# Two of VectorE's subtractions ahead of a sum and a product in the second layer's first attention

## The chip, the cores and the metric

The kernel runs on one core of a Trainium2 chip. The metric is device time in microseconds (us) of one execution; where several executions were timed, the median is given. The profile is of one execution on the same core; its times count from the start of its span.

The core has five engines that run side by side, each through its own list of instructions in order: TensorE (PE, matrix products; its weight loads are the rows PEld), VectorE (DVE), ScalarE (ACT), GpSimd (POOL) and SyncE (SP, which issues most transfers). They wait for one another by semaphores. SBUF is the memory on the core that all of them reach, PSUM the small memory in eight banks that TensorE writes and that DVE and ACT read.

## The reference, cut to what matters

Two transformer layers on `x` of 4 batches, 1024 tokens and 128 features. The first layer has a linear attention and a mixture of eight experts. The second layer, where the change lies, has an attention over 64 anchors in 16 heads and a gated feed-forward network:

```
h = layernorm(x) * (1 + ca) + sa
emb = h @ W_emb.T ; qk, v = split(emb)              # 16 heads of 64
attn = softmax(qk @ W_anchor.T * SCALE)             # over the 64 anchors: 1024 numbers a token
s = sum over tokens of attn ; recip = 1/s (0 where s is 0)
out = recip * (attn^T @ v)                          # over all tokens of a batch
out = attn @ out                                    # back to the tokens
x = x + ga * (out @ W_out.T + b_out)
h = layernorm(x) * (1 + cb) + sb
x = x + gb * ffn(h)
```

All arithmetic is float32. A product that has to be exact to float32 is made of three matrix products of rounded parts (F32R): each operand is split into a rounded high part and the remainder, `low = value - high`.

## The kernel before, in words

The second layer goes through the batches `b` = 0 to 3 one after the other. In a batch the tokens are eight tiles `t` = 0 to 7 of 128 tokens. For each tile the engines pass the work round like this:

- `h2_transposed` (PE, line 1653 by `transposes`): the normalized rows `hn` are transposed into a PSUM bank. ACT's `hT_attn` (line 725 by `from_psum`) copies the bank into `hTa[:, 0]`, rounded: the high part. DVE's `hT_attn` (line 1477) subtracts that from the bank and writes `hTa[:, 1]`: the low part. **This subtraction is what the change moves.** In batch 0 the rows come in four spans `s` of two tiles, so there are four of them: spans 2 and 3 feed tiles 4, 5 and 6, 7. In the later batches there are two.
- `logits(t)` (PE, lines 1657, 1660, 1661): six matrix products of `hTa` with the anchors into two PSUM banks.
- `neg_max(t)` (DVE): the largest logit of each head, negated (`nmax`, line 1491), its rounded part (`m`, line 1495, a cast) and its remainder (`m`, line 1496).
- `max_transposed(t)` (PE, line 1653), `maxT_out(t)` (ACT, line 716) and `shift(t)` (PE, line 1901) subtract the maximum from the logits in PSUM.
- the exponentials (ACT, line 987) go into `ring`, into one of two halves, by `t % 2`.
- `sums(t)` (DVE): the sum over the anchors (`lsum`, line 1506) and its reciprocal (`lrec`, line 1507). `scaled(t)` (DVE, line 1512): `ring` times `lrec`, a product over 128 x 1024 numbers. Tile 0 is scaled by POOL (line 675) instead.
- `gather(t)` (PE, line 1913) multiplies the tile's attention with `hn` and adds up over the tiles; `attn_transposed(t)` (PE, line 1653) transposes the attention into banks 0 and 1, from where ACT copies it to `attnT` (line 716).
- POOL adds each tile's attention to the running sum in `misc` (line 690, `pool_asum`). Between these additions it issues two indirect transfers each (line 642) that fetch the experts' results of the next batch. The exponentials of tile `t` write the half of `ring` that the addition of tile `t - 2` reads, and wait for it.

After tile 7 PE sums `misc` over its columns (line 2065, which waits for POOL's addition of tile 7), and from there DVE makes `srec` and `cmat`, PE the outputs, and the feed-forward network follows.

In batch 0 the preparation of the tiles is woven into this. `combine(0, s)` (DVE, lines 1438 to 1444 and the statistics at 1051 to 1056) adds up the first layer's two expert rows; POOL takes the inverse root (`rstd1`, line 649); `normalized("L1a", s, 0)` (DVE, line 1461) makes `hn`; POOL's `modulate` (lines 654 and 656) multiplies and adds the modulation; then come `h2_transposed` and the rest as above.

The transposed rows of spans 2 and 3 are put into bank 0, which `attn_transposed` uses too. So PE may not transpose the attention of tile 1 before DVE has subtracted span 2, nor that of tile 3 before span 3:

```
if b == 0 and h == 0 and t in (1, 3):
    pe.wait_ge(*dve_hTa.now(2 + t // 3, b))
```

Every engine works its own list strictly in order; the lists are the order in which the code is written, and no planner changes it. What stands behind a waiting instruction on its engine waits with it.

Of the kernel before, what the change touches and what calls it, by code (L numbers as in the profile page):

```python
# [122 lines left out]
def build(nc, ins, out):  # L123
    ctx = ExitStack()
    with ctx:
# [906 lines left out]
        def _(dve):  # L1032
# [5 lines left out]
            def settle(own, ins_):  # L1038
                chain = chains[own]
                chain[1] += 1  # L1040
                ins_.then_inc(chain[0], 1)
                dve.wait_ge(chain[0], chain[1])
# [443 lines left out]
            def neg_max(t, b):  # L1486
                dve.wait_ge(*pe_logits.now(t, b))
                k0, i = 2 + 2 * (t % 2), t % 2
                if t >= 2:
                    dve.wait_ge(*dve_max.now(t - 2, b))  # L1490
                settle(b, v.tensor_reduce(nmax[:, i, :], ps[:, k0:k0 + 2, :].rearrange("p k (h a) -> p (k h) a", a=A),  # L1491
                                          X, ALU.max, negate=True))
                if t >= 2:
                    dve.wait_ge(*pe_maxT.now(t - 2, b))
                settle(b, v.tensor_copy(m32[:, i, 0:H], nmax[:, i, :]))
                v.tensor_tensor(m32[:, i, H:2 * H], nmax[:, i, :], f(m32[:, i, 0:H]), ALU.subtract)\
                    .then_inc(*dve_max.raise_(t))
# [4 lines left out]
            def sums(t, b):  # L1502
                dve.wait_ge(*act_exp.now(t, b))
                if t == 1:
                    dve.wait_ge(*pool_attn0.now(0, b))
                settle(b, v.tensor_reduce(lsum[:, :], exponentials(t), X, ALU.add))  # L1506
                v.reciprocal(lrec[:, :], lsum[:, :]).then_inc(*dve_rec.raise_(t))
# [66 lines left out]
            for b in bs:  # L1574
# [9 lines left out]
                sums(1, b)  # L1584
                scaled(1, b)
                neg_max(3, b)
                sums(2, b)
                scaled(2, b)
                if b == 0:
                    hT_attn(2, 0)  # L1590
                    combine(0, 3)
                for t in range(4, T + 1):
                    if t < T:
                        neg_max(t, b)
                    if b == 0 and t == 4:
                        normalized("L1a", 3, 0)
                    sums(t - 1, b)
                    scaled(t - 1, b)
                    if b == 0 and t == 5:
                        hT_attn(3, 0)  # L1600

                dve.wait_ge(*pe_fin.now("s", b))
                v.tensor_scalar(srec[:, 0, :], ps[:, 5, 0:AC], TINY, None, ALU.is_ge)
# [537 lines left out]
```

## Time and profile before

| | us |
|---|---|
| median of three runs | 786.03 |
| lowest and highest | 785.18 and 786.83 |
| the profiled execution | 785.84 |
| its span (first to last instruction) | 784.1 |

The span holds 9644 instructions. PE is busy for 656.5 us (84% of it), DVE for 570.3 (73%), ACT for 400.9 (51%) and POOL for 271.5 (35%). Those shares are averages over the whole program; batch 0 of the second layer lies between about 300 and 440 us of it, and the change between 327 and 349 us.

In a timeline row stand the start, the duration, the engine, the line, the operation, the tile it writes and those it reads, the shape, how many equal ones are merged, and in brackets how long the engine had sat idle before it and what ended that. A duration runs from the start of an instruction to its end, and holds any time in which it stood on the engine and could not go on. In a row of the waits stand who waited for whom, the total in us, how often, and the longest.

### The profile page before, as it was taken

The page shows a single profiled execution, that of the slowest core. Times are in us where ns is not written, and L with a number is a line of the kernel's source. Part 1 is how long each engine was busy: PE and PEld are TensorE (multiplying, and loading weights), DVE is VectorE, ACT ScalarE, POOL GpSimd, SP SyncE. Part 2 cuts the span into 40 slices and gives each one's busy share as a digit, 9 for nine tenths or more (in the row PEclk, how much of TensorE's full clock was granted, in tenths as well). Part 3 has the DMA queues.
Part 4 walks back from the last instruction along what each step waited for, and adds up shares of the span by engine and source line. Part 5 has one row for each costly group of instructions (what it writes and reads, how often), then busy time and mean ns, then how long its engine had stood idle before and what let it go on. Part 6 is the DMA issues. An engine that isn't in the chain of part 4 may idle for free.

```text
span 784.1 us, 9644 instructions
## 1 busy us (share of the span) xinstructions
PE 656.5 (84%) x2985; PEld 474.0 (60%) x2985; DVE 570.3 (73%) x1443; ACT 400.9 (51%) x698; POOL 271.5 (35%) x227
## 2 busy tenths in 40 slices
PE   5577841199999995679989899999899899899897
PEld 3467731178888874345468656468555478556575
DVE  4988767568877746976977686976786866793763
ACT  3455443167777742325276444375444485452573
POOL 6346767400000016687202276202475220341100
PEclk9896655589999995889999999999999999999999
DMA  5631277778899721000000000000100000000000
GB/s 210 206 101 45 108 277 288 252 254 266 268 280 337 229 80 31 23 21 20 8 1 0 34 21 28 1 0 1 37 24 22 0 1 1 27 1 1 0 1 28
DMA packets 25780, 69.26 MB, mean 88 GB/s; under 512 B 5297, under 2 KB 8385, under 8 KB 24385
## 3 DMA queue, kind: packets, MB, share of 16 engines
q1 hardware_dynamic: 21632, 60.24, 22.3%
q0 software_dynamic: 4096, 8.40, 3.4%
q8 instruction: 25, 0.41, 0.2%
q14 instruction: 27, 0.21, 0.1%
HBM read 46.46 MB, written 22.16 MB: 88 GB/s over the span
## 4 chain that ended last, share of the span: by engine, by line
PE 61%; DVE 21%; issue 5%; ACT 4%; POOL 4%; DMA 3%; SPq 1%; DVEq 0%; ACTq 0%; POOLq 0%
PE ps L1657 15%; PE ps L1653 9%; PE ps L1659 8%; PE ps L1661 6%; PE ps L1660 6%; PE ps L1913 6%; DVE stats L1051 3%; POOL rows_by_expert L601 2%; PE ps L1901 2%; PE ps L1931 2%; DVE lsum L1506 2%; PE ps L1703 2%; DVE ring L1538 2%; DMA raw<-in_w 1%; DVE yb L1438 1%
## 5 line engine op out<-in xcount | busy, mean ns | idle before, releaser
L642 POOL DMA_INDIRECT yb<-y_by_expert,ypos x64 | 63.8, 997 | 158.3 <-DMA y_by_expert<-ysb 142.6
L1657 PE MATMUL ps<-hid,fh 128*128 128x512 f32 x256 | 103.3, 404 | 5.1 <-DVE hid L1522 5.1
L1659 PE MATMUL ps<-hid,fh 128*128 128x512 f32 x256 | 101.4, 396 | 0.0
L690 POOL TENSOR_TENSOR misc<-misc,ring 128x1024 f32<-128x1024 f32 x28 | 66.0, 2356 | 35.5 <-DVE ring L1512 30.4
L601 POOL DMA_INDIRECT rows_by_expert<-h,pos x64 | 68.9, 1076 | 25.3 <-issue 18.5
L1522 DVE TENSOR_TENSOR hid<-ring,hid 128x512 fp32r<-128x512 f32 x56 | 38.6, 689 | 41.3 <-ACT hid L930 39.7
L1657 PEld LDWEIGHTS ps<-hid,fh 128*128 128x128 f32 x256 | 48.1, 188 | 20.9 <-DVE hid L1522 10.4
L1913 PE MATMUL ps<-ring,hn 128*128 128x512 f32 x112 | 55.4, 617 | 5.0 <-DVE ring L1512 5.0
L1931 PE MATMUL ps<-attnT,cmat 128*128 128x512 f32 x128 | 56.9, 593 | 0.0
L987 ACT ACTIVATE ring<-ps 128x1024 f32<-128x1024 f32 x32 | 32.8, 1024 | 44.2 <-PE ps L1901 44.0
L1659 PEld LDWEIGHTS ps<-hid,fh 128*128 128x128 f32 x256 | 48.2, 188 | 10.5
L1491 DVE TENSOR_REDUCE nmax<-ps 128x16 f32<-128x1024 f32 x32 | 39.1, 1221 | 18.1 <-PE ps L1661 18.1
L716 ACT ACTIVATE attnT<-ps 128x512 f32<-128x512 f32 x64 | 36.9, 597 | 21.0 <-PE ps L1653 20.2
L1403 DVE TENSOR_TENSOR hid<-ring,hid 128x512 fp32r<-128x512 f32 (+1 forms) x46 | 28.1, 610 | 26.5 <-ACT hid L725 26.5
L1060 DVE TENSOR_TENSOR hid<-ring,hid 128x512 fp32r<-128x512 f32 (+1 forms) x70 | 44.7, 639 | 2.4
L1506 DVE TENSOR_REDUCE lsum<-ring 128x16 f32<-128x1024 f32 x32 | 38.9, 1214 | 5.7 <-ACT ring L987 5.4
L929 ACT ACTIVATE ring<-ps,fs 128x512 f32<-128x512 f32 x32 | 22.0, 686 | 40.4 <-PE ps L1659 40.0
L1653 PE MATMUL ps<-ident,ring 128*128 128x128 f32 x224 | 33.1, 278 | 7.5 <-DVE hTa L1477 7.3
L1931 PEld LDWEIGHTS ps<-attnT,cmat 128*128 128x128 f32 x128 | 23.7, 191 | 25.0 <-issue 23.9
L1512 DVE TENSOR_TENSOR ring<-ring,lrec 128x1024 f32<-128x1024 f32 x28 | 37.8, 1350 | 1.0
L1657 PE MATMUL ps<-hT,wbuf 128*128 128x512 f32 (+1 forms) x92 | 34.8, 378 | 3.3 <-issue 1.6
L1653 PEld LDWEIGHTS ps<-ident,ring 128*128 128x128 f32 x224 | 25.5, 142 | 18.9 <-issue 18.8
(323 smaller groups left out, 1681.2 us busy)
## 6 DMA issues: line engine op xcount, KB each, us to landing
wbuf<-w_split SPq DMA_DIRECT2D x46, 512.0 KB, 5.4
w_split<-parts SPq DMA_DIRECT2D x4, 2048.0 KB, 7.0
raw<-in_w SPq DMA_DIRECT2D x8, 512.0 KB, 8.9
xs<-rows_by_expert SPq DMA_DIRECT2D x16, 256.0 KB, 5.6
y_by_expert<-ysb SPq DMA_DIRECT2D x16, 256.0 KB, 4.8
ffn_raw<-in_ffn SPq DMA_DIRECT2D x1, 2816.0 KB, 11.2
rows_by_expert<-zeros SPq DMA_DIRECT2D x9, 256.0 KB, 2.3
xa<-in_x SPq DMA_DIRECT2D x4, 512.0 KB, 6.3
```

Of the source, the lines that this page charges most:

```text
L601: gp.indirect_dma_start(disp, bass.IndirectOffsetOnAxis(pos[:, b, k, t:t + 1].bitcast(U32), 0), h1[:, b % 2, t, :], None).then_inc(scatter ...
L642: gp.indirect_dma_start(yb[:, k, t, :], None, ydisp, bass.IndirectOffsetOnAxis(ypos[:, b, k, t:t + 1].bitcast(U32), 0))\
L690: gp.tensor_tensor(asum, asum, ring[:, 2 * (t % 2):2 * (t % 2) + 2, :] .rearrange("p a n -> p (a n)"), ALU.add).then_inc(*pool_asum.raise_(t))
L1060: v.tensor_tensor(dst_lo, src, f(dst_hi), ALU.subtract).then_inc(*ev.raise_(job))
L1506: settle(b, v.tensor_reduce(lsum[:, :], exponentials(t), X, ALU.add))
L1653: last_ = te.transpose(ps[0:rows_, bank, i * 128:(i + 1) * 128], s, ident[:, :])
L1657: te.matmul(out_, w(0), x(0), start=first, stop=False)
L1659: return te.matmul(out_, w(0), x(1), start=False, stop=last_)
L1660: te.matmul(out_, w(0), x(1), start=False, stop=False)
L1661: return te.matmul(out_, w(1), x(0), start=False, stop=last_)
L1913: last_ = te.matmul(ps[:, 6 + h, :], hn[:, t, :], attention(t, h), start=t == 0, stop=t == T - 1)
L1931: last_ = te.matmul(ps[:, 2 + g, :], cmat[:, k, :], attnT[:, k, g * GW:(g + 1) * GW], start=k == 0, stop=k == AC - 1)
```

## The change

In batch 0 the subtraction of span 2 is moved from behind `sums(2)` and `scaled(2)` to ahead of them, and the subtraction of span 3 from behind `sums(4)` and `scaled(4)` to ahead of them.

```diff
@@ -1584,20 +1584,21 @@
                 sums(1, b)
                 scaled(1, b)
                 neg_max(3, b)
+                if b == 0:
+                    hT_attn(2, 0)
                 sums(2, b)
                 scaled(2, b)
                 if b == 0:
-                    hT_attn(2, 0)
                     combine(0, 3)
                 for t in range(4, T + 1):
                     if t < T:
                         neg_max(t, b)
                     if b == 0 and t == 4:
                         normalized("L1a", 3, 0)
+                    if b == 0 and t == 5:
+                        hT_attn(3, 0)
                     sums(t - 1, b)
                     scaled(t - 1, b)
-                    if b == 0 and t == 5:
-                        hT_attn(3, 0)
```

No instruction is added or removed, on no engine, and only DVE's order differs. The first place is on DVE behind the maximum of tile 3; the names are those of the list above, `wait` names the semaphores that an instruction waits for (`act_hT`: ACT's rounded copy, `act_exp`: the exponentials, `dve_rec`: the reciprocal, `act_y0`: ACT's scaled expert rows).

```order
 L1495 CAST m<-nmax 128x16 [waits pe_maxT,dve_chain_b]
 L1496 TENSOR_TENSOR m<-nmax,m 128x16 [waits dve_chain_b]
-L1506 TENSOR_REDUCE lsum<-ring 128x16 [waits act_exp]
-L1507 RECIPROCAL lrec<-lsum 128x16 [waits dve_chain_b]
-L1512 TENSOR_TENSOR ring<-ring,lrec 128x1024 [waits dve_rec]
 L1477 TENSOR_TENSOR hTa<-ps,hTa 128x256 [waits act_hT]
+L1506 TENSOR_REDUCE lsum<-ring 128x16 [waits act_exp]
+L1507 RECIPROCAL lrec<-lsum 128x16 [waits dve_chain_b]
+L1512 TENSOR_TENSOR ring<-ring,lrec 128x1024 [waits dve_rec]
 L1438 SCALAR_TENSOR_TENSOR yb<-yb,wgt 128x128 [waits act_y0]
```

The sum, the reciprocal and the product of tile 2 now stand behind the subtraction of span 2 and its wait for ACT. The second place is behind the maximum of tile 5 on DVE; the order before (numbers are places in DVE's list):

```order
598 L1495 CAST m32<-nmax 128x16 [waits pe_maxT,dve_chain_b]
599 L1496 TENSOR_TENSOR m32<-nmax,m32 128x16 [waits dve_chain_b]
600 L1506 TENSOR_REDUCE lsum<-ring_52 128x16 [waits act_exp]
601 L1507 RECIPROCAL lrec<-lsum 128x16 [waits dve_chain_b]
602 L1512 TENSOR_TENSOR ring_52<-ring_52,lrec 128x1024 [waits dve_rec]
603 L1477 TENSOR_TENSOR hTa_54<-ps,hTa_54 128x256 [waits act_hT]
604 L1491 TENSOR_REDUCE nmax<-ps 128x16 [waits dve_max,pe_logits]
```

and the order of the changed kernel at the same place of the same engine:

```order
598 L1495 CAST m32<-nmax 128x16 [waits pe_maxT,dve_chain_b]
599 L1496 TENSOR_TENSOR m32<-nmax,m32 128x16 [waits dve_chain_b]
600 L1477 TENSOR_TENSOR hTa_54<-ps,hTa_54 128x256 [waits act_hT]
601 L1506 TENSOR_REDUCE lsum<-ring_52 128x16 [waits act_exp]
602 L1507 RECIPROCAL lrec<-lsum 128x16 [waits dve_chain_b]
603 L1512 TENSOR_TENSOR ring_52<-ring_52,lrec 128x1024 [waits dve_rec]
604 L1491 TENSOR_REDUCE nmax<-ps 128x16 [waits dve_max,pe_logits]
```

The subtraction of span 3 went from place 603 to place 600, and the three instructions of tile 4 one place back.

## Rows read from the trace of the kernel before

**Rows 1.** Waits of TensorE from 326 to 372 us (total, times, longest).
```profile
PE ps L1653 <- DVE hTa L1477: 7.3, 2, 3.7
```

**Rows 2.** Chain of work that ended last, 318 to 374 us (start, us, what).
```profile
328.78 2.56 DVE ring L1512
331.34 0.35 DVE hTa L1477
...
331.82 1.13 PE ps L1653 x8
...
348.73 0.42 DVE hTa L1477
...
353.98 1.91 PE ps L1913 x4
```

**Rows 3.** Timeline of ScalarE: the rounded copies of spans 2 and 3.
```profile
327.44 0.37 ACT L725 ACTIVATE hTa<-ps 128x256 fp32r<-128x256 f32 x1
...
344.45 0.38 ACT L725 ACTIVATE hTa<-ps 128x256 fp32r<-128x256 f32 x1
```

**Rows 4.** Timeline of VectorE, 327 to 355 us.
```profile
327.15 0.18 DVE L1496 TENSOR_TENSOR m<-nmax,m 128x16 fp32r<-128x16 f32 x1
327.25 1.21 DVE L1506 TENSOR_REDUCE lsum<-ring 128x16 f32<-128x1024 f32 x1
...
335.56 1.22 DVE L1491 TENSOR_REDUCE nmax<-ps 128x16 f32<-128x1024 f32 x1 [1.43 <-PE ps L1661]
336.82 2.99 DVE L1495 CAST m<-nmax 128x16 fp32r<-128x16 f32 x1
...
341.98 1.26 DVE L1512 TENSOR_TENSOR ring<-ring,lrec 128x1024 f32<-128x1024 f32 x1
...
344.41 0.19 DVE L1495 CAST m<-nmax 128x16 fp32r<-128x16 f32 x1
...
346.26 2.54 DVE L1512 TENSOR_TENSOR ring<-ring,lrec 128x1024 f32<-128x1024 f32 x1
...
353.36 1.22 DVE L1491 TENSOR_REDUCE nmax<-ps 128x16 f32<-128x1024 f32 x1 [4.23 <-PE ps L1661]
```

**Rows 5.** Timeline of GpSimd, 327 to 370 us.
```profile
327.90 2.35 POOL L690 TENSOR_TENSOR misc<-misc,ring 128x1024 f32<-128x1024 f32 x1
334.21 0.72 POOL L649 TENSOR_TENSOR rs_L1a<-ve_L1a,neghalf 128x2 f32<-128x2 f32 x1 [3.96 <-DVE ve_L1a L1056]
...
336.43 0.96 POOL L642 DMA_INDIRECT yb<-y_by_expert,ypos  x1 [0.30 <-issue]
337.42 2.35 POOL L690 TENSOR_TENSOR misc<-misc,ring 128x1024 f32<-128x1024 f32 x1
...
341.42 0.74 POOL L656 TENSOR_TENSOR hn<-hn,rows 128x256 f32<-128x256 f32 x1
...
345.35 2.36 POOL L690 TENSOR_TENSOR misc<-misc,ring 128x1024 f32<-128x1024 f32 x1
347.87 1.76 POOL L642 DMA_INDIRECT yb<-y_by_expert,ypos  x1 [0.16 <-POOL misc L690]
...
357.92 2.36 POOL L690 TENSOR_TENSOR misc<-misc,ring 128x1024 f32<-128x1024 f32 x1 [2.26 <-DVE ring L1512]
...
366.83 2.35 POOL L690 TENSOR_TENSOR misc<-misc,ring 128x1024 f32<-128x1024 f32 x1 [1.19 <-DVE ring L1512]
```

**Rows 6.** The page's costliest groups: the exponentials (total us, mean ns, idle before).
```profile
L987 ACT ACTIVATE ring<-ps 128x1024 f32<-128x1024 f32 x32 | 32.8, 1024 | 44.2 <-PE ps L1901 44.0
```

**Rows 7.** Chain of work that ended last: the column sums after tile 7.
```profile
369.66 1.68 PE ps L2065 x16
```

**Rows 8.** Timelines of VectorE and then GpSimd, 393 to 397 us.
```profile
393.92 1.41 DVE L1538 SCALAR_TENSOR_TENSOR ring<-ps,fs,ring 128x512 f32<-128x512 f32 x2
...
396.26 0.75 DVE L1538 SCALAR_TENSOR_TENSOR ring<-ps,fs,ring 128x512 f32<-128x512 f32 x1
...
394.06 1.01 POOL L649 TENSOR_TENSOR rs_L1b<-ve_L1b,neghalf 128x4 f32<-128x4 f32 x1 [6.58 <-DVE ve_L1b L1056]
```

## The prediction

> **What bounds the kernel now.** I read four views in this order. The waits of TensorE over the attention of batch 0 come first: the longest entry is the attention transposes waiting for the subtraction that the change moves, twice, 7.3 us in all and 3.7 at the longest [rows 1]. The chain of work that ended last shows whether that costs time: it runs through both subtractions, into PE's transposes at 331.82 and again behind 348.73 [rows 2]. So here the kernel waits for DVE's order and not for arithmetic. ScalarE's timeline then tells when the subtractions could have run: their rounded copies end at 327.44 + 0.37 = 327.81 and at 344.45 + 0.38 = 344.83 [rows 3], while the subtractions start at 331.34 and 348.73 [rows 2], 3.5 and 3.9 us later. Last come DVE's and POOL's timelines side by side. In them the product of tile 2 takes 2.56 us [rows 2] and that of tile 4 2.54 [rows 4], and both end 1.09 us after one of POOL's additions: 327.90 + 2.35 = 330.25 against 331.34, and 345.35 + 2.36 = 347.71 against 348.80 [rows 5]. A product stands still until POOL's addition is through, and then runs 1.09. That sets what the change is worth.
>
> **First subtraction (span 2).** DVE is through with the maximum of tile 3 at 327.33 [rows 4], waits 0.5 for ACT's copy (327.81), and subtracts from 327.85 to 328.26 (0.42, the duration at 348.73 [rows 2]). The wait is new, and sum 2 and product 2 are queued behind it. Sum 2 starts at about 328.2 instead of 327.25 [rows 4], 0.95 later. From sum to product is 1.53 (327.25 to 328.78), so product 2 is ready at 329.7. POOL's addition of tile 1 runs until 330.25, so product 2 ends at 331.34 as before. The 0.95 costs nothing, because that addition hides it with 0.5 to spare; without that cover it would cost 0.95.
>
> PE is let go at about 328.4 instead of 331.82: 3.4 earlier. From the transposes to the logits of tile 4 it took 335.56 - 331.82 = 3.74 [rows 2, 4], so at the same pace these are there by 332.1. DVE no longer has the subtraction between product 2 and the expert rows, so those end 0.35 earlier and maximum 4 starts at 333.7 instead of 335.56. It is then DVE that is late, and of the 3.4 only 1.85 is left.
>
> POOL's inverse root follows the statistics (334.21 - 0.34 = 333.87). Behind it stand two transfers, and addition 2 runs from 337.08 to 339.43. The cast of tile 4, which stood for 2.99 from 336.82 because it fell into a transfer's issue and then behind addition 2 [rows 4, 5], now comes at 334.96 and is over between 335.15 (0.19, as at 344.41) and 335.8, the end of the first transfer. Product 3 is ready between 337.4 and 338.2, stands behind addition 2 and ends at 339.43 + 1.09 = 340.5; before it ended at 341.98 + 1.26 = 343.24. DVE is 2.7 ahead.
>
> **Second subtraction (span 3).** POOL's two modulation instructions (0.74 each) come behind addition 2 and product 3: 340.5 to 342.05; before, the second ended at 342.16 [rows 5]. PE's two transposes and ACT's copy (0.38) follow at once, ending near 343.0. DVE does maximum 5 from 340.45, its cast waits for the modulation until 342.1, and from 342.3 DVE waits 0.7 for the copy. The subtraction runs 343.0 to 343.4 instead of 348.73 to 349.15: 5.7 earlier. Behind it product 4 is ready at 344.9, stands behind addition 3 (342.05, two transfers at 0.96 with gaps of 0.16 and 0.30, so 344.4 to 346.8) and ends at 347.9, before 348.80. For DVE's product this is a gain of only 0.9; for PE the whole wait goes. PE is busy with `gather` of tile 3 (1.91, as at 353.98 [rows 2]) until 344.4, transposes at once, and has logits 6 between 347.0 and 348.5 (the latter at the 4.1 that it took from 349.28 to 353.36). Maximum 6 starts at about 347.9 instead of 353.36 [rows 4]: 5.5 earlier.
>
> **What is late next.** POOL. Its list has 2.35 for each addition, 2 x 0.96 + 0.46 for the transfers between two of them, and each product of DVE holds a transfer that comes after it (1.76 instead of 0.96 at 347.87 [rows 5]). Carried on with these: addition 4 from 350.0 to 352.35, product 5 until 353.4, transfers until 355.55, addition 5 from 355.6 to 357.95. Before, addition 5 began at 357.92 after an idle 2.26. Product 6 ends at 359.0; the exponentials of tile 7 wait for addition 5 and take 1.02 [rows 6]; sum 7 and product 7 follow until 361.75; addition 6 runs to 364.1 and addition 7 to 366.5. Before, that was 366.83 + 2.35 = 369.18 [rows 5]: 2.7 earlier. PE, which was still transposing tile 7 then and began the column sums at 369.66 [rows 7], now waits for POOL and begins at 366.55: 3.1 earlier. What follows is bound by these sums, and the transfers for batch 1 end 2.7 earlier as well; batches 1 to 3 have no such subtraction there.
>
> So the forecast is 3.1 us less. The profiled execution took 785.84 (span 784.1 and 1.74 around it) and becomes 782.7; the median shown is 786.03, 0.19 above it, which gives 782.9.
>
> **Where a rule bears on it.** Two steps rest on what stands beside what. First, the sum needs the first subtraction to run beside POOL's addition of 327.90. The nearest row is DVE's arithmetic on one PSUM operand at 393.92: two instructions in 1.41, no longer than the single 0.75 each, with POOL's arithmetic from 394.06 to 395.07 beside the second [rows 8]. I take it as free; held, it gives rival (a). Second, the cast of tile 4 came at 336.82, during a transfer's issue that ended at 337.39, and still did not go until addition 2, begun at 337.42, was through at 339.77 [rows 4, 5]: whoever came later went first. If POOL goes first again, now through both transfers and addition 2, the cast ends at 339.5, product 3 at 343.1, the second subtraction at 345.0 and maximum 6 starts at about 349.2; POOL's list is 0.4 later throughout, and 2.7 are won instead of 3.1. The gap of 0.30 between the two transfers lets me take the earlier release, at 335.8 at the latest. The Trainium skill (SBUF — State Buffer, "Who interferes with whom") has VectorE and GpSimd share a pair of ports, whichever instruction starts first keeping it to its end and the other one blocking; an instruction of VectorE with at most one SBUF input, outside the two-port modes, does not contend. By that rule the subtraction is free and the waiting cast would go at the end of a transfer, as I take it (3.1); the row at 336.82 does not bear the second half out, and by it the sum is 2.7.
>
> **The rivals.**
> (a) The first subtraction is held by addition 1 until 330.25. Then it ends at 330.6, PE gains 1.0 instead of 3.4, product 2 ends at 333.3, 2.0 late; statistics, addition 2 and modulation come 1.6 later than before, addition 3 ends at 348.8, product 4 at 349.9; PE's second wait still goes, addition 7 ends at 368.5, and 0.7 is won: 785.3. For it speaks that the two start within 0.1 us; against it [rows 8].
> (b) POOL is not the bound: transfers and products fit beside one another, and PE's 5.5 at maximum 6 reaches the end: 780.5. For it speaks POOL's idle 2.26 and 1.19; against it that its list is full without them.
> (c) POOL is held more often than I counted. I let products 4, 5 and 6 each hold a transfer and product 7 hold addition 6. Each further hold costs between 0.8 (1.76 - 0.96 [rows 5]) and 1.1 (a whole product); two of them leave 1.5 to 0.9 of the 3.1: 784.5 to 785.1. For it speaks that POOL no longer has any idle to take them in; against it that its idle of 2.26 was itself a wait for product 5, which now comes 4 us earlier.
> (d) Slower: the second subtraction's wait for ACT's copy, with sum 4 and product 4 queued behind. Its copy hangs on POOL's modulation, PE and ACT. It decides from the point at which the copy comes later than the old subtraction, 348.73, 3.9 after the 344.83 of before; then every us more is lost. It would take the modulation being pushed behind cast, product 3 and addition 3 (2.99, 1.26 and 2.36 together 6.6) and give 2.7 more: 788.7. Against it: the modulation stands ahead of addition 3 in POOL's own list.
> (e) The change moves nothing that counts, because a third wait ends where these did: 786.0. The chain [rows 2] speaks against it.
>
> **How the numbers follow.** Forecast 0.70, (b) 0.08, (a) 0.06, (c) 0.07, (d) 0.06, (e) 0.03. About 0.2% (1.6 us) is what a measurement of this kernel can tell from no change. The forecast and (b) are faster, as is the lowest end of (c), 0.02 of it: 0.80. Same has (a), the rest of (c) and (e): 0.14. Slower: 0.06. The forecast's own range is 781.8 to 784.0 (the cast's two cases, modulation ahead of product 3 or behind it, one hold more or less: 0.4 to 1.1 each). With part of (b) and (c) the range is 781.0 to 785.0.
>
> **What the profile after would show.** Right: no wait of PE for `hTa` above 0.5 us; the first subtraction near 327.85 with 0.41; product 2 still ending at 331.3; the second subtraction near 343.0 after a short wait for ACT; POOL without idle ahead of additions 5 and 6; the column sums 2.5 to 3.5 earlier; the distance from there to the end as before. Wrong: a subtraction of 2 us or more beside addition 1, DVE idle by over 2 us ahead of the second subtraction, or column sums at 369 or later.

## The result: 783.6 us against 786.12, and the profile after

Over 20 runs each, the changed kernel takes a median of 783.6 us (780.14 to 786.72) and the kernel before 786.12 (783.06 to 789.57). The ratio is 0.9965, with an interval of 0.9951 to 0.9979: some 2.7 us less (1.7 to 3.9). The forecast was 782.9.

The profiled execution of the changed kernel took 786.72 (span 785.0), 0.9 longer than that of before. The subtractions are not the reason. The maximum of tile 3, ahead of everything that was moved, starts at 325.63 before; in VectorE's timeline of the changed kernel (start, duration, engine, line, operation, and in brackets the idle time before it) it stands as

```profile
328.89 1.21 DVE L1491 TENSOR_REDUCE nmax<-ps 128x16 f32<-128x1024 f32 x1
```

and so 3.27 later. What lies ahead of it varies from execution to execution: over the fourteen profiles of this study this instruction starts between 321.4 and 328.9. So I compare a stretch: from the start of maximum 3 to the start of the column sums. Before, it takes 43.87 us; with the change it runs from 328.89 to 370.12, so 41.23: 2.64 less, which agrees with the medians. Both are single profiles; a second one of the changed kernel took 42.33 (change_again, below). A time of after minus 3.27 stands on before's clock; all the comparisons below are made so.

TensorE's waits in the changed kernel (who waits for whom: total, times, longest), which answer [rows 1]:

```profile
PE ps L1654 <- DVE m L1496: 3.9, 2, 2.0
PE ps L1654 <- POOL hn L656: 3.2, 1, 3.2
PE ps L1914 <- DVE ring L1512: 1.3, 2, 0.7
PE ps L1654 <- DVE hTa L1477: 0.3, 1, 0.3
```

The 7.3 us for `hTa` have become 0.3. In their place stand 3.2 for POOL's modulation and 3.9 for the remainder of the maximum (`m`), which was 1.7 before. Behind both waits for `hTa`, TensorE also ran slowly in the kernel before: its granted clock was 0.62 (331.80 to 335.50) and 0.58 (349.20 to 353.30), and most of the logits of tiles 4 and 6 took 0.63 each. With the change the clock behind the first subtraction is 1.00 (331.60 to 334.10), and most of the logits of tile 4 take 0.40. The timeline of VectorE over the stretch, against [rows 4]:

```profile
331.10 0.42 DVE L1477 TENSOR_TENSOR hTa<-ps,hTa 128x256 fp32r<-128x256 f32 x1 [0.50 <-ACT hTa L725]
...
332.97 1.67 DVE L1512 TENSOR_TENSOR ring<-ring,lrec 128x1024 f32<-128x1024 f32 x1
...
338.26 0.17 DVE L1495 CAST m<-nmax 128x16 fp32r<-128x16 f32 x1
...
340.62 3.27 DVE L1512 TENSOR_TENSOR ring<-ring,lrec 128x1024 f32<-128x1024 f32 x1
...
346.46 0.42 DVE L1477 TENSOR_TENSOR hTa<-ps,hTa 128x256 fp32r<-128x256 f32 x1 [0.95 <-ACT hTa L725]
...
348.33 2.79 DVE L1512 TENSOR_TENSOR ring<-ring,lrec 128x1024 f32<-128x1024 f32 x1
351.44 1.22 DVE L1491 TENSOR_REDUCE nmax<-ps 128x16 f32<-128x1024 f32 x1 [0.32 <-PE ps L1662]
352.69 2.92 DVE L1495 CAST m<-nmax 128x16 fp32r<-128x16 f32 x1
...
357.27 1.22 DVE L1512 TENSOR_TENSOR ring<-ring,lrec 128x1024 f32<-128x1024 f32 x1
...
359.94 1.02 DVE L1495 CAST m<-nmax 128x16 fp32r<-128x16 f32 x1
...
365.89 1.48 DVE L1512 TENSOR_TENSOR ring<-ring,lrec 128x1024 f32<-128x1024 f32 x1
```

The first subtraction is at 331.10 (327.83 on before's clock) and the second at 346.46 (343.19), 5.5 earlier than at 348.73 [rows 2]. The cast of tile 4 at 338.26 takes 0.17 where it stood for 2.99 [rows 4]. But the cast of tile 6, at 352.69, now stands for 2.92, and that of tile 7, at 359.94, for 1.02 (0.54 before). The timeline of GpSimd beside it, against [rows 5]:

```profile
352.26 0.95 POOL L642 DMA_INDIRECT yb<-y_by_expert,ypos  x1 [0.30 <-issue]
353.22 2.35 POOL L690 TENSOR_TENSOR misc<-misc,ring 128x1024 f32<-128x1024 f32 x1
...
358.58 2.35 POOL L690 TENSOR_TENSOR misc<-misc,ring 128x1024 f32<-128x1024 f32 x1 [0.64 <-DVE ring L1512]
...
363.93 2.35 POOL L690 TENSOR_TENSOR misc<-misc,ring 128x1024 f32<-128x1024 f32 x1 [0.64 <-DVE ring L1512]
367.45 2.35 POOL L690 TENSOR_TENSOR misc<-misc,ring 128x1024 f32<-128x1024 f32 x1 [1.16 <-DVE ring L1512]
```

The cast starts while a transfer is being issued (352.26 to 353.21), the addition of tile 4 follows at once (353.22 to 355.57), and only then is the cast over, at 355.61. That is what happened to the cast of tile 4 before [rows 4, 5]. The cast of tile 7 starts during addition 5 and is over at 360.96, as that addition ends (360.93). Ahead of the additions of tiles 5, 6 and 7 POOL is idle for 0.64, 0.64 and 1.16. The timeline of TensorE, at its longest wait and at the end of the stretch:

```profile
345.32 0.69 PE L1654 MATMUL ps<-ident,hn 128*128 128x128 f32 x2 [3.20 <-POOL hn L656]
345.80 3.01 PE L1914 MATMUL ps<-ring,hn 128*128 128x512 f32 x4
...
367.42 1.98 PE L1914 MATMUL ps<-ring,hn 128*128 128x512 f32 x4 [0.66 <-DVE ring L1512]
...
370.12 1.84 PE L2066 MATMUL ps<-ones,misc 128*128 128x1 f32 x16
```

and the windows around the wait in the same kernel, for the clock (stretch, its length, busy time and instructions of PE, PEld, DVE, ACT and POOL, granted clock, DMA share, GB/s):

```profile
345.00:349.00 4.00, 3.68 (x10) 1.94 (x11) 2.91 (x7) 0.43 (x2) 3.54 (x4) 0.62 0.12 33
349.00:352.00 3.00, 2.99 (x17) 1.87 (x15) 2.68 (x2) 1.42 (x3) 2.79 (x2) 1.00 0.00 0
```

After 3.20 us of waiting for the modulation (`hn` L656), the gather of tile 3 (345.80) takes 3.01, where that of tile 7 (367.42) takes 1.98. The granted clock is 0.62 in that stretch and 1.00 behind it; taken finer, it is 0.50, the lower of its two levels, from 345.30 to 347.00. Behind the shorter waits of 1.99 (before 338.70) and 1.91 (before 355.88) in the same trace it is 1.00. The chain that ended last (start, us, what) joins these pieces, against [rows 2]:

```profile
340.38 2.38 POOL misc L690
...
344.54 0.73 POOL hn L656
...
346.00 2.81 PE ps L1914 x4
...
352.69 2.93 DVE m L1495
...
365.89 1.49 DVE ring L1512
...
370.28 0.79 PE ps L2066 x8
```

It runs through POOL (inverse root, transfers, addition 2, modulation), through the slow gather and the caught cast, and at the end through product 7 and TensorE. The two moved subtractions are no longer in it.

### The profile page after: what moved, and what is told of

Its sections match the earlier page's. It is cut to its first block, busy times and chain, and to the rows that moved or that the text cites. A ratio compares the mean times of both kernels' runs of the same rounds, so it can differ in the third digit from the quotient of the medians.

```text
span 785.0 us, 9644 instructions
## 1 busy us (share of the span) xinstructions
PE 657.6 (84%) x2985; PEld 474.3 (60%) x2985; DVE 572.3 (73%) x1443; ACT 400.9 (51%) x698; POOL 272.7 (35%) x227
## 4 chain that ended last, share of the span: by engine, by line
PE 61%; DVE 19%; POOL 8%; issue 6%; ACT 5%; DMA 1%; SPq 0%; DVEq 0%; ACTq 0%; POOLq 0%
PE ps L1658 15%; PE ps L1654 9%; PE ps L1660 8%; PE ps L1662 6%; PE ps L1661 6%; PE ps L1914 6%; POOL rows_by_expert L601 4%; DVE stats L1051 2%; PE ps L1932 2%; PE ps L1902 2%; PE ps L1704 2%; DVE ring L1538 2%; DVE yb L1438 1%; DVE cmat L1614 1%; DVE lsum L1506 1%
## 5 line engine op out<-in xcount | busy, mean ns | idle before, releaser
L1512 DVE TENSOR_TENSOR ring<-ring,lrec 128x1024 f32<-128x1024 f32 x28 | 39.4, 1408 | 1.0
L1654 PE MATMUL ps<-ident,xs 128*128 128x128 f32 x78 | 13.0, 284 | 28.7 <-DMA xs<-rows_by_expert 28.7
L1914 PEld LDWEIGHTS ps<-ring,hn 128*128 128x128 f32 x112 | 19.5, 194 | 28.5 <-issue 20.2
```

The lines of the kernel that those rows point to most:

```text
L1654: last_ = te.transpose(ps[0:rows_, bank, i * 128:(i + 1) * 128], s, ident[:, :])
L1914: last_ = te.matmul(ps[:, 6 + h, :], hn[:, t, :], attention(t, h), start=t == 0, stop=t == T - 1)
```

## The experiments

Each kernel was timed beside the kernel before on one chip, except change_again, which ran once. The ratio is the recorded one; the medians of a kernel and of the kernel before beside it (786.80, 787.33 or 787.03 in the later sessions) give a quotient that differs from it by up to 0.0017. The stretch is read from one profile. All expectations but those of change_again, add4_waits, add46_wait and change_early_nocast use a first measure of it: from the start of the remainder of tile 3, 1.52 us behind maximum 3, to the column sums as the chain places them, 0.16 later. By it the stretch is 42.51 before and 39.86 with the change, some 1.36 less than by the table; afterwards the table's measure is used.

| kernel | stretch from maximum 3 | median (runs) | ratio to before (interval) |
|---|---|---|---|
| before | 43.87 | 786.12 (20) | |
| the change | 41.23 | 783.6 (20) | 0.9965 (0.9951 to 0.9979) |
| first_only | 40.79 | 783.71 (12) | 0.9950 (0.9927 to 0.9974) |
| second_only | 42.33 | 785.67 (12) | 0.9977 (0.9959 to 0.9995) |
| ptr_cast | 41.21 | 782.67 (8) | 0.9943 (0.9917 to 0.9969) |
| early_dma | 39.56 | 782.23 (7) | 0.9936 (0.9910 to 0.9962) |
| no_cast | 41.67 | 783.98 (10) | 0.9958 (0.9929 to 0.9987) |
| gather_first | 43.41 | 783.73 (11) | 0.9948 (0.9920 to 0.9977) |
| first_early | 42.99 | 786.0 (10) | 0.9977 (0.9949 to 1.0006) |
| first_early_nocast | 40.73 | 782.03 (10) | 0.9916 (0.9890 to 0.9942) |
| change_again | 42.33 | 786.01 (1) | |
| add4_waits | 41.97 | 784.79 (10) | 0.9963 (0.9933 to 0.9993) |
| add46_wait | 41.50 | 785.92 (10) | 0.9977 (0.9951 to 1.0002) |
| change_early_nocast | 39.52 | 780.09 (6) | 0.9907 (0.9871 to 0.9943) |

The diffs below are against the changed kernel.

### change_again: how far one profile can be trusted

This is the changed kernel unaltered, run and profiled once more.

> The changed kernel once more, unaltered, to see how far one profile stands for others. Measure from here on: the stretch from the start of maximum 3 on VectorE to the start of the column sums on TensorE (timeline rows), 43.87 before and 41.23 with the change. All engines wait only for one another there, so both theories expect 41.2 within 0.5, with the cast of tile 6 at 2.9; a difference of over 1 would mean that which instruction is caught changes from one execution to the next.

It took 42.33, not 41.2 within 0.5. The timeline of VectorE in it:

```profile
350.95 2.78 DVE L1495 CAST m<-nmax 128x16 fp32r<-128x16 f32 x1
...
358.35 1.23 DVE L1491 TENSOR_REDUCE nmax<-ps 128x16 f32<-128x1024 f32 x1 [1.72 <-PE ps L1662]
359.61 0.17 DVE L1495 CAST m<-nmax 128x16 fp32r<-128x16 f32 x1
```

The cast of tile 6 is caught again (350.95, 2.78); that of tile 7 is not (0.17, where it stood for 1.02 in the first profile). And maximum 7 waits 1.72 for TensorE, where it waited 0.19. One of the six logits products of tile 7 in TensorE's timelines, first of this execution and then of the first profile:

```profile
355.97 0.63 PE L1661 MATMUL ps<-anch,hTa 128*128 128x512 f32 x1
...
357.31 0.40 PE L1661 MATMUL ps<-anch,hTa 128*128 128x512 f32 x1
```

Behind the caught cast TensorE had waited about as long in both (1.77 here, 1.91 there), but then its granted clock was 0.60 here (354.00 to 358.30) and 1.00 there (355.80 to 358.60). From maximum 3, maximum 7 starts 1.5 later here; the free cast of tile 7 gives back 0.85, and 1.1 is left at the column sums. So the same program can meet either clock behind such a wait, and the clock shifts what comes after, so that an instruction is caught in one execution and free in the other. One profile's stretch is good to about 1 us; smaller differences in the table are not findings.

### first_only and second_only: the two halves

Against the changed kernel, first_only is

```diff
-                    if b == 0 and t == 5:
-                        hT_attn(3, 0)
                     sums(t - 1, b)
                     scaled(t - 1, b)
+                    if b == 0 and t == 5:
+                        hT_attn(3, 0)
```

> Only the subtraction of span 2 is moved; that of span 3 stays behind product 4. Measure: the stretch from the start of maximum 3's remainder on VectorE to the start of the column sums on TensorE, 42.5 us before and 39.9 with the whole change. Theory A (TensorE's waits are gone early, and what is left is set by GpSimd's list of modulation, transfers and additions and by VectorE's casts that get caught behind it, so the two moves are not additive): product 4 no longer stands behind addition 3, the old subtraction of span 3 ends about 3.4 us earlier than before by itself, when TensorE is still busy with the gather of tile 3; stretch 39.5 to 40.3, whole time about 0.3% less than before. Theory B (each of the two waits of TensorE, 3.72 and 3.59 us, gives back its own half): stretch 41.2, whole time 0.15% less.

and second_only

```diff
-                if b == 0:
-                    hT_attn(2, 0)
                 sums(2, b)
                 scaled(2, b)
                 if b == 0:
+                    hT_attn(2, 0)
                     combine(0, 3)
```

> Only the subtraction of span 3 is moved; that of span 2 stays behind product 2. Same stretch. Theory A: addition 3 and product 4 end as before, but TensorE goes on with tile 3 at once, maximum 6 starts 4 to 5 us earlier than before, additions 5 to 7 lose their idle, and the column sums come about 2.2 us earlier: stretch 39.9 to 40.7, whole time 0.2 to 0.3% less. Theory B: stretch 41.2, whole time 0.15% less; the sum of both single moves equals the whole.

In the stretch of these expectations first_only took 39.43 (0.07 below the first theory's 39.5 to 40.3) and second_only 40.96 (0.26 above that theory's range, and nearer to the rival's 41.2). That is too near to both to decide by second_only. Each half alone gains, 3.08 and 1.55, but together they gain 2.65 and not 4.6; in the ratios 0.9950 times 0.9977 would be 0.9927, and the whole has 0.9965. Against the rival that shares the gain out between the halves stands first_only, which by it had to take 41.2 and 0.15% less time; its interval (0.9927 to 0.9974) leaves that out. In first_only the subtraction of span 3 stands behind product 4 again (timeline of VectorE):

```profile
342.91 1.22 DVE L1512 TENSOR_TENSOR ring<-ring,lrec 128x1024 f32<-128x1024 f32 x1
344.05 0.42 DVE L1477 TENSOR_TENSOR hTa<-ps,hTa 128x256 fp32r<-128x256 f32 x1
```

Product 4 runs free in 1.22 here, where it takes 2.79 in the whole change, and the subtraction behind it starts at 344.05. TensorE waits for `hTa` 0.3 us in all, as with the whole change: once the first move has brought everything forward, there is no second wait left to remove. That the whole would be slower than the first half (41.23 against 40.79; 0.9965 against 0.9950) is inside the error of both measurements.

### ptr_cast: is it the form of the cast

```diff
-                settle(b, v.tensor_copy(m32[:, i, 0:H], nmax[:, i, :]))
+                settle(b, v.tensor_scalar(m32[:, i, 0:H], nmax[:, i, :], ones[:, 0:1], None, ALU.mult))
```

> The whole change, and each cast of a maximum is written as a product with a column of ones read from memory (same values). Theory A: the instruction no longer stands still beside GpSimd's transfers and additions; the cast of tile 6, 2.92 us in the changed kernel, takes 0.2, and TensorE goes on by 2.7 us earlier there, but GpSimd's additions then bind, so the stretch goes from 39.9 to about 39.4 only; the casts of the later batches (0.5 to 1.0 us each) get shorter without changing the time by more than 0.5 us. Theory B (TensorE's waits alone decide): 39.9, no change; and if what caught the cast were the arrival of its operands and not GpSimd, it would still take 2.9.

The instruction in the place of the cast of tile 6, in VectorE's timeline of this kernel:

```profile
345.59 2.54 DVE L1495 TENSOR_SCALAR m<-nmax,ones 128x16 fp32r<-128x16 f32 x1
```

The multiplication by a column of ones stands for 2.54 behind the addition of 345.74 as the cast did. So this other form is caught as well. The stretch (41.21, 39.85 by the first measure) is the second theory's 39.9.

### early_dma: POOL's modulation earlier

Two transfers that stand ahead of addition 2 are issued while POOL waits 3.6 us for the statistics.

```diff
+                        gather(b + 1, places[2:4])
                         rstd1("L1a", 3, 0)
...
-                    if more and t < T - 2:
+                    if more and t < T - 2 and (b or t > 1):
```

> The whole change, and in batch 0 GpSimd issues the two transfers of its first step ahead of the inverse root, in the 3.6 us in which it waits for the statistics of span 3, instead of behind it. Theory A (GpSimd's list is the bound between the two subtractions and after): addition 2 starts 2.4 us earlier, the modulation ends 2.4 earlier, and the column sums come 1.5 to 2.5 earlier than with the change alone: stretch 37.4 to 38.4, whole time 0.5 to 0.65% below before. Theory B (GpSimd is hidden): stretch 39.9, as with the change.

It took 38.20 in the stretch of the expectation, 1.66 less than the change, as the first theory expected. That fits the late modulation as what bound the changed kernel, though 1.66 is not far above what two profiles of one kernel differ by, and the intervals of the times overlap; first_early, below, adds to it. TensorE's waits in this kernel say what binds now:

```profile
PE ps L1655 <- DVE m L1497: 5.0, 3, 3.8
```

The wait for `hn` is gone, and the one for the remainder has grown to 5.0, since the casts of tiles 4, 5 and 6 are now caught (timeline of VectorE, same kernel):

```profile
336.50 1.99 DVE L1496 CAST m<-nmax 128x16 fp32r<-128x16 f32 x1
...
344.38 2.11 DVE L1496 CAST m<-nmax 128x16 fp32r<-128x16 f32 x1
...
350.94 1.23 DVE L1496 CAST m<-nmax 128x16 fp32r<-128x16 f32 x1
```

### first_early: the second move with POOL early

This is first_only with early_dma's edit.

> Only the first subtraction moved, and GpSimd's two transfers ahead of the inverse root. The first alone gave a stretch of 39.43 and the transfers with the whole change 38.49. Theory A (the second move only makes VectorE wait for ScalarE's copy with sum 4 and product 4 behind it): better than both, 37.6 to 38.3. Theory B (the second move is worth its wait of TensorE once GpSimd is out of the way): worse than 38.49, by up to 3.6.

Its longest wait for the subtraction, in TensorE's timeline:

```profile
349.44 1.76 PE L1655 MATMUL ps<-ident,ring 128*128 128x128 f32 x8 [2.82 <-DVE hTa L1478]
```

TensorE waits 2.82 for the subtraction, and the stretch is 42.99 against early_dma's 39.56. With the modulation early, the second move is worth 3.4 us in these two profiles; with it late (41.23 against 40.79 without it), nothing that could be measured. The theory that the first half alone would be the better base fell. The whole times point the same way, 0.9977 against 0.9936, with intervals that overlap.

### no_cast: no casts at all

The maximum is written rounded in the first place and its remainder is left at zero (so the exponentials are shifted by the rounded maximum; the remainder's place is cleared once).

```diff
-                settle(b, v.tensor_reduce(nmax[:, i, :], ps[:, k0:k0 + 2, :].rearrange("p k (h a) -> p (k h) a", a=A),
-                                          X, ALU.max, negate=True))
...
-                settle(b, v.tensor_copy(m32[:, i, 0:H], nmax[:, i, :]))
-                v.tensor_tensor(m32[:, i, H:2 * H], nmax[:, i, :], f(m32[:, i, 0:H]), ALU.subtract)\
-                    .then_inc(*dve_max.raise_(t))
+                v.tensor_reduce(m32[:, i, 0:H], ps[:, k0:k0 + 2, :].rearrange("p k (h a) -> p (k h) a", a=A),
+                                X, ALU.max, negate=True).then_inc(*dve_max.raise_(t))
```

> The whole change, and in all batches the maximum's sum-free form: the reduction writes the rounded maximum straight into the place that is transposed, and the cast and the remainder are left out (their half is zero; softmax does not depend on which shift is taken, as long as all of a head's logits get the same). Theory A (what the moves leave on the table are VectorE's casts that stand still behind GpSimd's transfers and additions): no instruction between maximum and transpose can be caught, tile 6 gets its 2.9 us back, and the stretch from the start of maximum 3's end to the column sums falls from 39.9 to 39.0 or less, where GpSimd's list binds; in the later batches, where 0.5 to 1.0 us of each cast is standing still beside a busy TensorE, 0 to 1 us a batch is won. Theory B (the gain is TensorE's two waits and nothing else is in the way): 39.9 less the 0.4 that a cast takes alone, at most once a tile on the path, and nothing in the later batches.

The stretch came to 41.67 (40.3 by the first measure), not 39.0 or less. Products 3 and 7 in VectorE's timeline of this kernel:

```profile
336.88 3.69 DVE L1507 TENSOR_TENSOR ring<-ring,lrec 128x1024 f32<-128x1024 f32 x1
...
361.07 3.42 DVE L1507 TENSOR_TENSOR ring<-ring,lrec 128x1024 f32<-128x1024 f32 x1
```

They now stand for 3.69 and 3.42, where they took 3.27 and 1.48 with the change. Without casts, DVE arrives earlier at the next instruction that needs what POOL holds, and that one is caught. In the later batches something is won: from the start of the column sums to the end of the span it takes 413.6 us here and 414.9 with the change, within the 0 to 1 us a batch that was expected.

### gather_first: TensorE no longer idle ahead of the gather

```diff
-                        if b == 0 and t in (3, 5):
-                            h2_transposed(2 + t // 5, 0)
+                        if b == 0 and t == 3:
+                            h2_transposed(2, 0)
...
+                        if b == 0 and t == 5:
+                            h2_transposed(3, 0)
```

(The second one stands behind `gather(t - 2, b)`.)

> The whole change, and on TensorE in batch 0 the gather of tile 3 stands ahead of the transposes of span 3 instead of behind them. In the changed kernel TensorE idles 3.2 us ahead of those transposes, waiting for GpSimd's modulation, and the gather behind them takes 3.0 us at a granted clock of 0.62 where it takes 1.9 at 1.00. Theory A: the gather fills that idle (from 13.5 us after maximum 3's remainder), the clock stays at 1.00, the second subtraction comes 0.6 us later but the transposes of tile 3 1.3 us earlier; maximum 6 then waits for product 4 and starts 0.4 us earlier, its cast comes early enough in the transfer's issue not to be caught; stretch 39.3 to 39.5. If the cast is caught all the same: 39.6 to 39.9.

The cast of tile 6 and products 5 to 7 in VectorE's timeline of this kernel:

```profile
352.31 0.17 DVE L1495 CAST m<-nmax 128x16 fp32r<-128x16 f32 x1
...
354.30 2.40 DVE L1512 TENSOR_TENSOR ring<-ring,lrec 128x1024 f32<-128x1024 f32 x1
...
359.70 2.57 DVE L1512 TENSOR_TENSOR ring<-ring,lrec 128x1024 f32<-128x1024 f32 x1
...
363.90 3.93 DVE L1512 TENSOR_TENSOR ring<-ring,lrec 128x1024 f32<-128x1024 f32 x1
```

Here the cast of tile 6 is free (0.17), and instead products 5, 6 and 7 stand for 2.40, 2.57 and 3.93. In TensorE's timeline the gather of tile 3 is

```profile
343.92 3.16 PE L1914 MATMUL ps<-ring,hn 128*128 128x512 f32 x4 [1.82 <-DVE ring L1512]
```

still slow, at a granted clock of 0.60 (343.90 to 347.30): it now waits for product 3 instead of the modulation, and so there is idle time ahead of it either way. That the idle time makes it slow is not shown; a wait of 2.00 before 338.68 in this trace is followed by a clock of 1.00. The expected 39.3 to 39.9 were missed by far (42.05 by the first measure). The times (0.9948) cannot be told from the change's, so the longer stretch is that of one profile, of the slowest of the eleven executions (788.99).

### add4_waits and add46_wait: who goes first

One more wait on POOL lets the cast of tile 6 go ahead of addition 4, and in the second kernel also product 7 ahead of addition 6.

```diff
+                    if b == 0 and t == 4:
+                        pool.wait_ge(*dve_max.now(6, b))
```

> The whole change, and in batch 0 GpSimd's addition 4 waits for maximum 6 (its remainder) besides product 4. Theory A (an addition that has all it needs takes the shared pair already while the transfer ahead of it is issued, and holds whatever VectorE starts after that; the cast of tile 6 stood 2.92 because of that): with the added wait the cast takes 0.2 to 0.5 although the same transfer is being issued, and addition 4 starts no more than 0.3 later than before. What comes of the time is open: GpSimd is then busy without a gap, and product 7 may be caught behind addition 6, as with the gather moved: stretch 40.6 if not, 42.5 to 43.5 if so. Theory B (the transfer's issue itself or the operands hold the cast): the cast still takes 0.7 to 2.9 and addition 4 moves with it.

The transfer ahead of addition 4 and that addition, in GpSimd's timeline of add4_waits:

```profile
348.65 0.95 POOL L642 DMA_INDIRECT yb<-y_by_expert,ypos  x1 [0.30 <-issue]
349.94 2.38 POOL L692 TENSOR_TENSOR misc<-misc,ring 128x1024 f32<-128x1024 f32 x1 [0.34 <-issue]
```

and the cast of tile 6 and product 7 in VectorE's:

```profile
349.25 0.35 DVE L1497 CAST m<-nmax 128x16 fp32r<-128x16 f32 x1
...
360.59 3.94 DVE L1514 TENSOR_TENSOR ring<-ring,lrec 128x1024 f32<-128x1024 f32 x1
```

The cast starts at 349.25, again within a transfer's issue (348.65 to 349.60), and is over at 349.60, with the issue. It takes 0.35 where it took 2.92; what differs is that the addition behind the transfer had to wait. The place within the issue is not the difference: the cast starts 0.60 into it here and 0.57 in change_again, where it stood for 2.78. So the mechanism is shown: a cast caught late in a transfer's issue stands until its end, and where POOL's addition has by then all that it needs, the addition goes first. (A cast early in one is not held: that at 338.26 of the changed kernel starts 0.17 into the transfer that POOL issues from 338.09 to 339.09, and takes 0.17. At 0.39 there is one of each: the cast of tile 4 before, with an addition that followed at once, stood for 2.99, and that of tile 7 in change_again, with an addition that still waited for product 6, took 0.17.) What the mechanism's removal was to bring did not come: products 5, 6 and 7 are caught now (2.14, 2.57 and 3.94; the transfer and the addition that hold product 7 are at 360.11 and 361.07). The stretch, 41.97, lies between the two that were expected, 40.6 with product 7 free and 42.5 to 43.5 with it caught.

```diff
-                    pool.wait_ge(*dve_attn.now(t, b))
+                    pool.wait_ge(*dve_attn.now(t + (b == 0 and t == 6), b))
```

> As the kernel in which addition 4 waits for maximum 6, and addition 6 waits for product 7 instead of product 6. Theory A: neither the cast of tile 6 nor product 7 can be caught; additions 6 and 7 follow product 7 back to back and the column sums wait for them: stretch 40.3 to 41.0, two added waits and not slower than the change. Theory B: each wait can only delay GpSimd, addition 6 by 1 to 2 us, and the column sums with it: 42 to 43.

Product 7 in VectorE's timeline of add46_wait:

```profile
363.01 1.23 DVE L1514 TENSOR_TENSOR ring<-ring,lrec 128x1024 f32<-128x1024 f32 x1
```

and additions 6 and 7 in GpSimd's:

```profile
364.32 4.85 POOL L692 TENSOR_TENSOR misc<-misc,ring 128x1024 f32<-128x1024 f32 x2 [0.84 <-DVE ring L1514]
```

Both are free now (0.35 and 1.23). But the additions of tiles 6 and 7 then run one behind the other (4.85) and TensorE's column sums wait for them. The stretch is 41.50, half a us above the expected 40.3 to 41.0, and the time (0.9977) is no better than the change's.

### first_early_nocast and change_early_nocast: what is left to win

The first has first_only's order, the second the whole change; both take early_dma's and no_cast's edits, the latter with the same remainder of zero.

> Only the first subtraction moved, GpSimd's two transfers ahead of the inverse root, and cast and remainder left out as in the kernel without them. Theory A: with the casts gone, additions 2 to 4 catch only products; TensorE's waits for the maxima of tiles 4 and 5 (3.8 and 0.9 us with the early transfers) go and with them its reduced clock; stretch 35 to 36.5, whole time 0.8 to 1.1% below before. Theory B: the two edits overlap, no better than the better of them by itself (38 to 39).

> The whole change, GpSimd's two transfers ahead of the inverse root, and cast and remainder left out. With the first subtraction alone the same two edits left TensorE waiting 4.0 us for the second subtraction. Theory A (the second move costs 0.4 as long as GpSimd's modulation is late, and is worth 3.4 once the transfers are out of its way, 42.99 against 39.56): stretch 36.5 to 38.0, 1 us less in the later batches, whole time 0.9 to 1.1% below before. Theory B (the second move is worth nothing): 40.5 to 41, whole time 0.84% below, as with the first alone.

The first took 0.9916 of the time before (0.9890 to 0.9942), within the 0.8 to 1.1% that its first theory expected, but its stretch is 40.73 (39.4 by the first measure) and not 35 to 36.5: TensorE waits 4.0 us for the second subtraction, which stands behind a product held for 3.05.

The second has the lowest time of the study, 780.09 against 787.03 for the kernel before on the same chip (0.9907, 0.9871 to 0.9943). Its interval lies below that of the change (0.9951 to 0.9979), but takes in that of the first kernel. The whole time is as expected, though its interval holds the second theory's 0.84% as well; the stretch, 39.52, lies between the two theories' (36.5 to 38.0 and 40.5 to 41). Product 7 in its VectorE timeline:

```profile
358.00 3.93 DVE L1508 TENSOR_TENSOR ring<-ring,lrec 128x1024 f32<-128x1024 f32 x1
```

Products 4 to 7 all stand behind an addition, the seventh for 3.93. Over early_dma (0.9936, an interval that overlaps) nothing is gained in the stretch (39.52 against 39.56). Behind the column sums 1.3 us are: from their start to the end of the span it is 413.3 us, against 414.6 in early_dma; the casts are missing in the later batches as well.

## Why the prediction held, and which steps did not

**First subtraction.** As told: 327.83 on before's clock (327.85 in the prediction), and 0.42 long. It starts 0.07 ahead of POOL's addition, so that this profile alone does not show that an addition leaves it free; in change_again it starts 0.15 into the addition (329.44 against 329.29) and takes 0.42 as well. Product 2 ended at 331.37 (331.34 in the prediction), held by that addition, so that the new wait cost nothing; maximum 4 started at 333.73 (333.7), cast 4 was free, and product 3 ended at 340.62 (340.5). The 3.74 from the transposes to the logits of tile 4 did not hold: at a granted clock of 1.00 it took 2.5 (331.67 to 334.14). That had no effect, as DVE was the later one. Rivals (a) and (e) are out.

**Second subtraction.** As told within 0.3: the modulation ended at 341.99 (342.05) and the subtraction started at 343.19 (343.0), after an idle 0.95 (0.7). Product 4 ended at 347.85 (347.9), and maximum 6 started at 348.17 (347.9). Rival (d) is out: the wait was short. What the step left out is TensorE. I took the gather of tile 3 at 1.91; after 3.20 us of idleness it took 3.01, at a granted clock of 0.62. That maximum 6 came on time all the same is in part luck: the prediction's later bound for its logits, 348.5, had them at the slow pace of before, and in the run the gather was slow instead and the logits were not (most took 0.40 each).

**What is late next: wrong.** Two steps failed. The cast of tile 6 was taken as free, though [rows 4] showed one caught; in the run it stood for 2.92, so product 5 ended at 355.2, not at 353.4. Of the 5.2 us that maximum 6 was earlier, that cast took 2.75 back. And POOL was to be the bound, without idle, and the column sums to wait for it. In truth POOL waited 0.64, 0.64 and 1.16 for products, and the end came by product 7 and TensorE: column sums at 367.01 by the chain, predicted 366.55. The last addition nevertheless ended at 366.53, predicted 366.5. That is two errors against one another, and the end met by luck: the prediction charged the catches to products 4 to 7, each holding or held by POOL; in the run only product 4 held a transfer (1.77 at 350.19), the caught casts of tiles 6 and 7 took the place of the rest, and products 5 to 7 ran in 1.22, 1.23 and 1.48. gather_first and add4_waits show that they come back when the cast of tile 6 goes free. So of the 3.1 forecast 2.64 were won in the stretch, by another path at its end. Rival (c), still more holds, is out. Rival (b) had it right that POOL is not the bound at the end, and wrong that the gain at maximum 6 gets there. The 2.7 that the prediction gives for a cast of tile 4 held through addition 2 is near the measured gain by chance: that cast was free.

**The rule weighed.** The cast of tile 4 was forecast to be over at once or, at the latest, at the end of a transfer. The latter is the rule of the Trainium skill (SBUF — State Buffer, "Who interferes with whom"), by which the instruction that issues first keeps the shared ports to its end. That cast ran in 0.17 early in the first transfer's issue and was not held at all, so it decides nothing. Casts that start during an addition agree with the rule: that at 336.50 in early_dma is over at 338.49, as the addition ends (338.45). The cast of tile 6 in the changed kernel does not: it starts at 352.69, ahead of the addition at 353.22, and goes after it; in add4_waits it goes at the end of the transfer. Here the measured rows differ from the rule, if an instruction issues where its row starts: not the order of the two starts decides, but whether POOL's next instruction is ready when the transfer ends. The half of the rule on the subtraction agrees with change_again's 0.42 beside an addition.

**What stays open.** Whether the second move adds to the first, with POOL's modulation late, is below the error of these runs. One kernel's stretch differed by 1.1 us between two executions (41.23 and 42.33) and the rows put that down to the granted clock behind the caught cast (1.00 and 0.60); why it fell in one and not in the other is open. The variation in the first layer was not examined.

## What to carry to other kernels

Gains of two moved waits need not add up: after the first move, look again whether the second wait still ends last, and what must be early (here POOL's modulation) for it to count. Where two engines stand in one another's way, an edit that frees one instruction can hand the wait to the next one, as no_cast, gather_first and add4_waits did; price the whole sequence, not the instruction. Compare a stretch between two fixed instructions rather than two spans, and profile the same kernel twice before reading differences of 1 us.

## What was not expected of the hardware

A cast of 128x16 (0.17 us alone) stood for 2.92 us because it started within a transfer's issue that was followed at once by an addition, and took 0.35 when that addition had to wait for it and started 0.34 us after the issue. Another, early in such an issue, took 0.17. A multiplication by a column of ones was caught in the same way (2.54). The gather on TensorE took 3.01 us after a wait of 3.20 (granted clock 0.62) and 3.16 after one of 1.82 (0.60), against 1.98 at 1.00. But a wait of much the same length can go either way: behind 1.77 in change_again the clock was 0.60, behind 1.91 in the first profile of the same kernel 1.00.
